# LN1 of tiles 1 to 3 on VectorE, tile 0's FFN in the gates' banks, quantization rounding on ScalarE, first weight chunks cast while loaded

### What is the reference?

```python
x = x + minGRU(LN(x))         # 2 products 1024x1024, scan over time, LN
x = x + ffn(LN(x))            # 1024 -> 4096 -> 1024, gelu
x = x + rwkv(LN(x))           # k, v, r products, WKV scan, product with Wo
x = x + tanh(LN(x) @ W1.T @ A1 @ A2 + bias)
# the weights of ffn are quantized first (fake quantization), and have a low-rank part:
scale = max(abs(W)) / 127
Wq = clip(round(W / scale), -128, 127) * scale
y = x @ Wq.T + b + 2 * (x @ A.T) @ B.T
```

### Which lines change?

LN1 of tiles 1 to 3 moves from GpSimd to VectorE (`norm1`), a quarter at a time at given steps. The rounding of the quantization moves from VectorE to ScalarE (`quant_round`), at the head of a step. Tile 0's `fc` and `pr` take their banks from ring L, and the first low-rank product of a step comes first on TensorE. The cast of the RWKV weights to DRAM moves from tile 2 into the RWKV block of tile 0, before GpSimd's last product there; the ten chunks which that block needs are cast by GpSimd's own loads into LW (`l1_cast`). The tables of the steps shift a little.

```diff
-LN1_AT = {0: {0: range(0, 4), 1: range(4, 8)}, 1: {3: range(0, 4), 4: range(4, 8)}, 2: {4: range(0, 4), 5: range(4, 8)}}
-ROW1_AT = {0: 1, 1: 4, 2: 5}
+LN1_AT = {0: {0: range(0, 4), 1: range(4, 8)}, 1: {3: range(0, 4), 4: range(4, 8)}, 2: {5: range(0, 4), 6: range(4, 8)}}
+ROW1_AT = {0: 2, 1: 5, 2: 7}
+NORM1_AT = {0: {3: (0,), 4: (1,), 5: (2,), 6: (3,)}, 1: {6: (0,), 7: (1,), 8: (2,), 9: (3,)}, 2: {8: (0, 1), 9: (2,), 10: (3,)}}
 HS_LATE = {6: range(0, 4), 7: range(4, 7)}
 HS_SOON = {3: range(0, 2), 4: range(2, 4), 5: range(4, 5), 6: range(5, 6), 7: range(6, 7)}
-HS_AT = {0: HS_SOON, 1: HS_LATE, 2: HS_LATE, 3: HS_SOON}
+HS_AT = {0: HS_SOON, 1: HS_LATE, 2: {7: range(0, 7)}, 3: HS_SOON}
...
-QUANT = {1: (0, 0, 0, 0, 0, 0, 0, 0, 0, 0, 0, 0, 2, 2), 2: (1, 1, 1, 2, 2, 2, 2, 2, 3, 2, 2, 2, 2, 2),
-         3: (2, 2, 2, 2, 2, 2, 2, 2, 3, 2, 2, 2, 2, 2)}
-FFCAP = {2: (1, 1, 1, 1, 1, 1, 2, 2, 3, 2, 2, 2, 2, 2), 3: (1, 1, 1, 1, 1, 1, 2, 2, 3, 2, 2, 2, 2, 2)}
+QUANT = {1: (0, 0, 0, 0, 0, 0, 0, 0, 0, 0, 0, 0, 2, 2), 2: (1, 1, 1, 2, 2, 2, 2, 2, 2, 2, 2, 2, 2, 2),
+         3: (2, 2, 2, 2, 2, 2, 2, 2, 2, 2, 2, 2, 2, 2)}
+FFCAP = {2: (2,) * STEPS, 3: (2,) * STEPS}
...
-Q_EARLY = 18
+Q_EARLY = 24
...
-            b = bank(F, "scale", w)
+            b = bank(L, "scale", w)
...
-            b = bank(F, "fc", t, f)
+            ring = L if t == 0 else F
+            b = bank(ring, "fc", t, f)
...
-            b = bank(F, "pr", t, hf, m)
+            ring = L if t == 0 else F
+            b = bank(ring, "pr", t, hf, m)
...
-            tw.wait_ge(*LWD[n % 3].at(n))
+            tw.wait_ge(*(LWC if n < 10 else LWD)[n % 3].at(n))
...
-            if n + 3 < 12 * NT:
+            if 10 <= n + 3 < 12 * NT:
...
+                quants = list(quant_at[t, s])
+                if quants:
+                    lora(quants.pop(0))
...
+        def norm1(n, j):
+            js = slice(2 * j, 2 * j + 2)
+            vw.wait_ge(*ROW.at("l", n))
+            vw.wait_ge(*XIN[n, j // 2].at())
+            if (n, j) > (1, 0):
+                vw.wait_ge(*XN1.at(*((n, j - 1) if j > 0 else (n - 1, 3))))
+            ve.tensor_sub(TMP[:], X[n][:, js, :], bc(MU[0][:], 2)).then_inc(XNS.mark(n, j), 1)
+            vw.wait_ge(*XNS.at(n, j))
+            if n >= 2:
+                vw.wait_ge(*PH.at(n - 2, KT - 1))
+            if n == 3:
+                vw.wait_ge(*XNO[1].at(1))
+            ve.tensor_mul(XB[n % 2][:, js, :], TMP[:], bc(RS[0][:], 2)).then_inc(XN1.mark(n, j), 1)
+            vw.wait_ge(*XN1.at(n, j))
+            ve.tensor_add(X[n][:, js, :], X[n][:, js, :], XB[n % 2][:, js, :]).then_inc(YS.mark(n, j), 1)
...
-            ve.tensor_scalar(q[:], q[:], QS[:, o + 1:o + 2], MAGIC, OP.mult, OP.add).then_inc(QR.mark(n), 1)
...
+                for j in NORM1_AT.get(t, {}).get(s, ()):
+                    norm1(t + 1, j)
...
+        def quant_round(n):
+            j, b = n // 4, quant_buf(n)
+            w, o = ("fc", 0) if j % 8 < 4 else ("pr", 4)
+            q = QB[b]
+            sw.wait_ge(*QBD[b].at(n))
+            sw.wait_ge(*QSC.at(w, "inv2"))
+            se.activation(q[:], q[:], AF.Identity, scale=QS[:, o + 1:o + 2], bias=SM[:, 121:122]).then_inc(QR.mark(n), 1)
...
+                for n in quant_at[t, s]:
+                    quant_round(n)
...
-                if ROW1_AT.get(t) == s:
-                    ln1(t + 1)
-                if (t, s) == (0, 2):
+                if (t, s) == (0, 5):
+                    gw.wait_ge(*RED.at(nfill - 1))
...
-                if (t, s) == (2, 6):
+        def l1_cast(n):
+            if n >= 3:
+                gw.wait_ge(*l1_w_used(n - 3))
+            else:
+                gw.wait_ge(*PH.at(3, KT - 1))
+            out, src = (LW[n % 3][:, 0:3 * D], KVR[n]) if n < 8 else (LW[n % 3][:], WO[n - 8])
+            ge.dma_start(out=out, in_=src, max_dma_last_dim=8192).then_inc(LWC[n % 3].mark(n), 16)
+        for n in range(3):
+            l1_cast(n)
+        for v in range(NT):
+            for m in range(KT):
+                if v == 0 and m < 7:
+                    l1_cast(m + 3)
+                if (v, m) == (0, 7):
                     cast(KVRC, KVRD, KVR)
                     cast(WOC, WOD, WO)
-        for v in range(NT):
-            for m in range(KT):
...
-            if n >= 3:
-                yw.wait_ge(*l1_w_used(n - 3))
-            else:
-                yw.wait_ge(*PH.at(3, KT - 1))
+            yw.wait_ge(*l1_w_used(n - 3))
...
-                if (t, s) == (0, 10):
+                if (t, s) == (0, 12):
                     x_half(2, 0)
```

More of the change, by code:

```diff
@@ L255, in program @@
     FPD = [ev("ffn_w_in%d" % i, 16) for i in range(3)]
+    LWC = [ev("l1_w_cast%d" % i, 16) for i in range(3)]
     LWD = [ev("l1_w_in%d" % i, 16) for i in range(3)]
@@ L259, in program @@
     CONST, DR1 = ev("const"), ev("dr1")
+    XNS, XN1, YS = ev("ln1_sub"), ev("xn"), ev("y_in")
     RED, MXALL, QSC = ev("reduced"), ev("max_all"), ev("scale")
@@ L265, in program @@
     XSUB, XH = ev("x1_sub"), ev("x1_hat")
-    QR, QW = ev("quant_round"), ev("quant_w")
+    QW = ev("quant_w")
     X2 = ev("x2")
@@ L278, in program @@
     LSC = ev("lora_scaled")
+    QR = ev("quant_round")
     HMD = ev("hm")
@@ L284, in program @@
     SQG = ev("stat_sq_pool")
-    XNS, XN1, YS = ev("ln1_sub"), ev("xn"), ev("y_in")
+    YS0 = ev("y_in0")
     MXC = ev("max_one")
@@ L403, in scale @@
             tw.wait_ge(*MXC.at(w))
-            b = bank(F, "scale", w)
+            b = bank(L, "scale", w)
             te.matmul(b[:, 0:1], ONE1[:], MX[0:1, 33:34], start=True, stop=True).then_inc(PSC.mark(w), 1)
-            F.give("scale", w)
+            L.give("scale", w)
         def lora(n):
@@ L447, in fc @@
             ins.then_inc(PFC.mark(t, f), 1)
-            F.give("fc", t, f)
+            ring.give("fc", t, f)
             if f % 4 == 3:
@@ L462, in pr @@
             ins.then_inc(PPR.mark(t, hf, m), 1)
-            F.give("pr", t, hf, m)
+            ring.give("pr", t, hf, m)
             if m % 2 == 1:
@@ L553, in pe @@
                         ended.append("fc" if nfill == 32 else "pr")
-                for n in quant_at[t, s]:
+                for n in quants:
                     lora(n)
@@ L563, in pe @@
                             stat("l3", 0, num - 2)
-                if (t, s) == (3, 6):
-                    stream[t, s] += [("l1", 0), ("l1", 1), ("l1", 2)]
         for t in range(1, NT + 1):
@@ L607, in bank_of @@
     def bank_of(kind, *key):
-        ring = F if kind in ("comp", "scale", "lora", "fc", "pr") else L
+        ring = F if kind in ("comp", "lora") or kind in ("fc", "pr") and key[0] > 0 else L
         return ps(ring.bank[(kind,) + key])
@@ L668, in h_add @@
             for m in range(KT):
-                vw.wait_ge(*YS.at(t, m // 2))
+                vw.wait_ge(*(YS0.at(m // 2) if t == 0 else YS.at(t, m // 2)))
                 ve.scalar_tensor_tensor(X[t][:, m, :], H[:, m, :], SM[:, 24 + m:25 + m], X[t][:, m, :],
                                         OP.add, OP.add).then_inc(X1.mark(t, m), 1)
+        def norm1(n, j):
[13 more added lines that the diff above has]
+            ve.tensor_add(X[n][:, js, :], X[n][:, js, :], XB[n % 2][:, js, :]).then_inc(YS.mark(n, j), 1)
         def x1_sub(t):
@@ L713, in quant @@
             j, u = divmod(n, 4)
[L714 to L719, removed]
-            ve.tensor_scalar(q[:], q[:], QS[:, o + 1:o + 2], MAGIC, OP.mult, OP.add).then_inc(QR.mark(n), 1)
+            q = QB[quant_buf(n)]
             vw.wait_ge(*QR.at(n))
@@ L862, in dve @@
         vw.wait_ge(*XH.at("ln1", 1))
-        nfill, ended = 0, []
+        nfill, ended, scaled = 0, [], []
         for t in range(NT + 1):
@@ L882, in dve @@
                     x1_scale(t)
-                if ended:
-                    scale_end(ended.pop())
+                for j in NORM1_AT.get(t, {}).get(s, ()):
+                    norm1(t + 1, j)
+                if scaled:
+                    scale_end(scaled.pop())
+                scaled, ended = ended, []
                 for c in fills:
@@ L1076, in act @@
                     stat("l", t + 1, kk, X[t + 1][:, kk, :])
+                if ROW1_AT.get(t) == s + 1:
+                    row_a("l", t + 1)
                 if ROW1_AT.get(t) == s:
-                    row_a("l", t + 1)
                     row_b("l", t + 1)
@@ L1170, in max_one @@
             ge.tensor_reduce(MX[0:1, 33:34], MX[:, 32:33], AX.C, OP.max).then_inc(MXC.mark(w), 1)
[L1172 to L1191, removed]
         for h in range(2):
@@ L1205, in pool @@
             gw.wait_ge(*XH.at("ln1", j // 2))
-            ge.tensor_add(X[0][:, js, :], X[0][:, js, :], XB[0][:, js, :]).then_inc(YS.mark(0, j), 1)
+            ge.tensor_add(X[0][:, js, :], X[0][:, js, :], XB[0][:, js, :]).then_inc(YS0.mark(j), 1)
         nfill, ncomp = 0, 0
```

### What did one profiled run look like?

The page is one execution under the profiler, slowest core; times in us unless marked ns, Lnnn a source line. Parts: engine busy times, 40 slices in busy tenths (PEclk is TensorE's granted clock), DMA queues, the critical chain, the costliest instruction groups (busy, mean ns, idle before and its releaser), DMA issues.

```text
span 1593.2 us, 15277 instructions; the slowest of 8 cores (1570.0 to 1593.2 us)
## 1 busy us (share of the span) xinstructions
PE 1146.7 (72%) x4612; PEld 459.2 (29%) x4612; DVE 916.4 (58%) x1282; ACT 602.8 (38%) x923; POOL 162.1 (10%) x100
## 2 busy tenths in 40 slices
PE   1724775557625687766789899899698997980955
PEld 0201322212101232212234334344343443430322
DVE  2577759563715555456367932579433785328864
ACT  2523464335513203343142353424534344530433
POOL 2450034000800000000000200001000011000110
PEclk9876888777757777767799999999899998995977
DMA  9469554652299733525434425245253433320321
GB/s 190 117 153 245 180 132 141 203 203 87 79 157 168 206 116 119 178 80 192 151 108 147 162 100 221 109 146 179 86 198 124 156 137 133 114 105 0 126 79 53
DMA packets 48127, 222.30 MB, mean 140 GB/s; under 512 B 4400, under 2 KB 10672, under 8 KB 34992
## 3 DMA queue, kind: packets, MB, share of 16 engines
q1 hardware_dynamic: 38800, 193.02, 36.5%
q0 software_dynamic: 9248, 28.31, 9.9%
HBM read 210.83 MB, written 38.80 MB: 157 GB/s over the span
## 4 chain that ended last, share of the span: by engine, by line
PE 48%; DVE 22%; issue 13%; DMA 10%; ACT 6%; DVEq 1%; POOL 0%; SPq 0%; ACTq 0%; POOLq 0%
PE PS L446 13%; PE PS L461 13%; DMA QB<-WQ 6%; PE PS L510 4%; PE PS L498 3%; PE PS L486 3%; PE PS L398 3%; DVE ALF L812 3%; DVE FP L731 2%; PE PS L375 2%; DMA MB<-WQ 2%; PE PS L380 2%; PE PS L360 2%; DVE MX L695 2%; PE PS L361 2%
## 5 line engine op out<-in xcount | busy, mean ns | idle before, releaser
L446 PE MATMUL PS<-XF,FP 128*128 128x512 bf16 x1024 | 279.5, 439 | 97.8 <-DVE FP L731 48.3
L461 PE MATMUL PS<-HM,FP 128*128 128x512 bf16 x1024 | 246.3, 400 | 12.6 <-DVE FP L731 12.6
L446 PEld LDWEIGHTS PS<-XF,FP 128*128 128x128 bf16 x1024 | 109.6, 109 | 261.0 <-issue 174.7
L1034 ACT ACTIVATE HM<-PS,SM,QS 128x512 bf16<-128x512 f32 x128 | 98.0, 778 | 220.0 <-PE PS L446 219.8
L360 PE MATMUL PS<-SQC,ONES 128*128 128x512 bf16 x160 | 69.2, 432 | 144.3 <-ACT SQQ L954 120.5
L461 PEld LDWEIGHTS PS<-HM,FP 128*128 128x128 bf16 x1024 | 103.9, 102 | 148.3 <-issue 40.1
L953 ACT ACTIVATE SQC<-X 128x512 bf16<-128x512 f32 x124 | 77.4, 624 | 176.2 <-DVE X L740 118.9
L731 DVE SCALAR_TENSOR_TENSOR FP<-QB,PS 128x512 bf16<-128x512 f32 x128 | 82.3, 684 | 99.2 <-PE PS L419 57.4
L740 DVE SCALAR_TENSOR_TENSOR X<-PS,QS,X 128x512 f32<-128x512 f32 x64 | 47.6, 748 | 148.7 <-PE PS L461 146.1
L1236 POOL TENSOR_TENSOR RW<-NUM,DEN 128x512 bf16<-128x512 f32 x32 | 43.1, 1346 | 871.6 <-ACT DEN L1125 871.6
L695 DVE TENSOR_REDUCE MX<-MB 128x1 f32<-128x1024 f32 x64 | 75.0, 1206 | 29.6 <-DMA MB<-WQ 29.5
(11 more groups left out here) (117 smaller groups left out, 1622.0 us busy)
## 6 DMA issues: line engine op xcount, KB each, us to landing
FP<-QD SPq DMA_DIRECT2D x48, 1024.0 KB, 4.9
MB<-WQ SPq DMA_DIRECT2D x64, 512.0 KB, 4.9
QB<-WQ SPq DMA_DIRECT2D x64, 512.0 KB, 5.3
LW<-KVRD SPq DMA_DIRECT2D x32, 768.0 KB, 4.4
QD<-FP SPq DMA_DIRECT2D x16, 1024.0 KB, 5.0
X<-XT SPq DMA_DIRECT2D x8, 1024.0 KB, 11.5
LW<-WOD SPq DMA_DIRECT2D x8, 1024.0 KB, 5.9
LW<-WCD SPq DMA_DIRECT2D x8, 1024.0 KB, 4.9
```

The source lines that it names most:

```text
L446: ins = te.matmul(b, w[:, kk, fs], XF[:, kk, :], start=(kk == 0), stop=(kk == KT - 1))
L461: ins = te.matmul(b, w[:, kk, os_], HM[:, kk, :], start=(kk == 0), stop=(kk == 15))
L1034: se.activation(HM[:, f % 16, :], bank_of("fc", t, f), AF.Gelu, bias=SM[:, 88 + f:89 + f], scale=QS[:, 0:1]).then_inc(HMD.mark(t, f), 1)
```

### What were the times without the change?

| | |
|---|---|
| time, median of 3 | 1596.6 us (1595.65 to 1598.67) |
| profiled execution: its own time, its span | 1594.26 us, 1593.2 us |
| TensorE (PE) busy | 1146.7 us, 72% |
| VectorE (DVE) busy | 916.4 us, 58% |
| ScalarE (ACT) busy | 602.8 us, 38% |
| GpSimd (POOL) busy | 162.1 us, 10% |
| chain that ended last | PE 48%, DVE 22%, issue 13%, DMA 10%, ACT 6% |

### Did it help?

The kernel now needs 3.6% less time.

The kernel became faster: ratio 0.9638 to the kernel before, 95% interval 0.9585 to 0.9691. Before took 1597.63 us (median of 4 runs), so the ratio is 58 us. The four runs of the new kernel were 1536.05, 1544.27, 1581.85 and 1649.96 us; in the last two the cores of one die had a lower granted clock than those of the other, and the ratio leaves them out. So what the prediction has to be held against is about 1540 us. The profiled execution took 1544.27 us, span 1543.0 us (1594.26 and 1593.2 before).

The account below looks back on a forecast made before the run. The prediction took waits on quantization loads in tile 2's preparation, then TensorE itself after tile 1's FFN starts, as the bound; -43 - 20 + 10 + 20 + 3 = -30 us gave 1567 us, range 1532 to 1594.

Parts of the forecast that it names:

- The cast as the main gain: Tile 2's preparation: moving the RWKV weights' cast out saves 40 to 45 of 88.6 us of waits on quantization loads.
- The return of the cast: First RWKV block: FFN loads queue behind SyncE's wait for the cast, delaying the second projection half; about 20 us lost.
- The outcome that the forecast named for the other side: Moved cast starves the FFN's weight stream for 80 us, TensorE loses 60 or more: 1605 us; chance of slower 0.11.
- Banks and rounding, 20 us: Tiles 2 and 3: separate banks and rounding taken from VectorE shorten 28 steps by about 0.7 us each, 20 us saved.
- LN1 on VectorE, 10 us lost: LN1 costs VectorE 13.7 us a tile, 41 in all; rounding returns 53, tile 1's share falls into load waits.
- Casting ten chunks while they load, 3 us: First RWKV block: casting ten chunks while they load doubles their reads, 3 us lost.

### Why was the prediction right in its direction and wrong in its reasons?

The forecast was 1567 us, from a sum of -43 (cast out of tile 2), -20 (banks and rounding), +10 (LN1), +20 (cast in the RWKV block) and +3 (chunks cast while loaded). The kernel came to about 1540 us, ratio 0.9638, inside the range of 1532 to 1594, with 58 us won where 30 were forecast.

The main cause is how TensorE's products share PSUM banks in the steps of tiles 2 and 3, and in what order they stand there. Two steps of the experiments lead from the old time to the new. The tables alone, which put the FFN's groups two at a time into fewer steps, took the old kernel to a ratio of 0.9897: 16 us. The new kernel with the old banks and the old order stood at the same place, 0.9896, so the rest of the change (cast, LN1, rounding) added nothing measurable there. From 0.9896 to 0.9638, 41 us, is what banks and order are worth together. That makes 57 of the 58 us. Of the 41, the order is the larger part: with it alone put back the new kernel lost 28 us (0.9816), which leaves 13 for the banks. In the old kernel with the new tables the banks were worth 20 us (0.9897 to 0.9773). These parts are differences of ratios whose own intervals reach 3 to 9 us to either side.

The two traces show where the 41 us lie. From the FFN's layer norm of tile 1 to tile 1's long `fc` run the kernel with banks and order put back took 485.6 us and the new one 442.3 us. In this stretch nearly the same matmuls (1136 and 1139 records) kept TensorE busy for 329.9 and for 304.1 us, at a mean granted clock of 0.75 and 0.81. (Outside it the new kernel's trace is 5 us longer.) So 26 of these 43 us are matmuls that ran faster, and only 17 are waits that are gone. The forecast, which priced shorter steps, had no term for faster matmuls. Since nothing but banks and order differs between the two kernels, these brought the higher clock too.

Point by point:

- **The cast as the main gain: wrong.** It was to win 43 us in tile 2 and give back 23. Moved alone in the old kernel, it left the time at a ratio of 1.0040 (0.9995 to 1.0084); put back at its old place in the new kernel, it left it at 0.9652 against 0.9638. The step that failed is the pair of sizes. The stretch of tile 2 where the three loads had taken 88.6 us went from 103.6 to 75.3 us, and to 73.0 us with the cast moved alone: 28 to 31 us won, not 43, since other work of those steps stands there when the waits are gone. And the stretch of the return grew by 36 us; 20 were forecast.
- **The return of the cast: right in its mechanism, too small.** The forecast was that the projections would stand behind loads that wait for the cast, and so it was: SyncE's load of the next block's first chunk waits for the cast, and FFN loads stand behind it in SyncE's order. In the new kernel SyncE issued nothing from 841.4 to 899.4 us; the cast took 76.0 us to land. SyncE's wait for the cast, then SyncE's issues, then TensorE's idle time ahead of `pr`:

```profile
SPq L124 <- DMA KVRD<-KVR: 49.7, 1, 49.7
```

```profile
841.05 0.32 SPq L1316 DMA_DIRECT2D LW<-WCD  x1
899.39 0.32 SPq L1316 DMA_DIRECT2D LW<-KVRD  x1
899.81 1.52 SPq L1309 DMA_DIRECT2D FP<-QD  x3
```

```profile
924.13 6.22 PE L468 MATMUL PS<-HM,FP 128*128 128x512 bf16 x19 [34.15 <-DMA FP<-QD]
```

  Here L124 is the wait, L1316 the load of a chunk of RWKV weights, L1309 that of an FFN chunk and L468 `pr`. The forecast left out that the loads issued at last then meet the cast's second part, the output weights (landing 101.3 us after their issue): the first FFN chunk took 24 us, where the median on the page is 4.9. The outcome that the forecast named for the other side, a weight stream starved so long that TensorE loses 60 us or more, overshot: TensorE stood 34 us.
- **Banks and rounding, 20 us: about right in size, and all of it the banks'.** The forecast took 0.7 us a step. The rounding is worth nothing measurable: back on VectorE the time was the same (0.9631). It takes 1233 ns a piece on ScalarE against 829 on VectorE, and ScalarE's rounding stands in the chain of the steps. The banks are worth 13 us in the new kernel with the old order and 20 us in the old kernel with the new tables. Over five gate steps of tile 3 the mean step was 15.3 us with old banks and old order and 14.6 with the banks apart: 0.7 us.
- **The order and the tables were not in the sum at all.** This is where the forecast failed most. The diff shows both, a low-rank product taken out to the head of the step and the FFN's groups two at a time, and they are worth 28 us (order) and 16 us (tables). With the order the same mean step went from 14.6 to 12.0 us. In one such step the chain with the old banks and order holds two writes by VectorE and a low-rank product between them ahead of `fc`, 2.35 us from the first write to `fc`, and in the new kernel none; and the same 16 matmuls took 5.13 us there instead of 6.36, at a higher granted clock (0.70 against 0.56).
- **LN1 on VectorE, 10 us lost: likely right.** Put back on GpSimd the kernel was 8 us faster by the middle (0.9585, 0.9564 to 0.9606, against 0.9638, 0.9585 to 0.9691; the intervals overlap). VectorE spends 44 us on it, where 41 were estimated from an operation of twice the size. That most of it falls into places where VectorE waits, as forecast, fits the 8 us, and was not shown apart from that.
- **Casting ten chunks while they load, 3 us: not tried by itself.** No run separates it from the cast.

So the time fell inside the range in good part by luck, because errors cancelled: the cast was taken for 20 us net (43 less 20 and 3) and is worth none that can be measured, and the schedule on TensorE was taken for 20 us and is worth 57 with the tables.

### What carries over to other kernels?

When two kinds of product take turns in a small ring of banks, look in the chain for product, eviction (the write that empties a bank), product, eviction ahead of the long matmuls; separate banks take a link out of a step (0.7 us of 15.3 here), and moving the short product to the head of the step hides its eviction under other work (a further 2.6 us here). Waits in the chain are worth what the stretch shortens by when they are gone, not their length: here 89 us of waits were worth 28 to 31, so price the stretch by its other work. And a large background transfer that is moved needs a look at every in-order queue at its new place, above all at what stands behind the first load that waits for it; one held back by an engine's old work also starts earlier once that work is moved away.

### What did the runs show of the hardware?

- The same matmuls ran at a higher granted clock in the denser schedule. From tile 2's FFN norm to tile 3's the mean granted clock was 0.75 with banks and order as before and 0.84 in the new kernel, a mean over stretches at the two levels of 1.2 and 2.4 GHz, and nearly the same matmuls (430 and 437 records) took 133.3 and 118.3 us. With the order alone as before it was 0.77 (434 records in 129.1 us), so most of the rise came with the order. In the second phase 48 matmuls of 512 columns took 10.36 us, 216 ns each, at a granted clock of 1.00. The Trainium skill, TensorE: Matmul & The Clock Gate, "Wait — 56ns, not 53.3ns?", gives 215.7 ns from start to start at 512 columns and 2.4 GHz, and 426.7 ns at 1.2 GHz. The trace agrees with the first; the 398 ns per matmul in a step with shared banks (6.36 us for 16, at a granted clock of 0.56) lie near the second.
- A cast from DRAM to DRAM slowed the loads beside it. Its first part, 6 MB, took 73 to 92 us to land in all kernels. In the old kernel loads of 512 KB took 23.2 us in the median from 430 to 560 us, beside the cast; with the cast alone moved away they took 4.5 us from 430 to 540 us. The cast's queue and the loads' had 47.8% and 37.4% of the DMA engines' time beside each other. The Trainium skill, DMA: Bandwidth & Descriptors, "Queues, rings and completion order", says that each DMA engine takes the queues that have work in turn, packet by packet. The shares fit that, but no run here shows the turns themselves.
- LN1's operations on 128 x 1024 elements took 1210 to 1226 ns on VectorE (new kernel) and 2461 to 2665 ns on GpSimd (old kernel). The slower engine was no worse a place for them: with LN1 put back on GpSimd the new kernel took 1529.60 to 1533.71 us, against 1536.05 and 1544.27.
